# Handovers between the stages of an eight-core transformer kernel: rotary tables folded a stage ahead, first FFN norms evicted whole, last transposes deferred

**Trace summary.** One profiled execution on the slowest core, in us unless ns is written; L12 is line 12 of the kernel. 1 busy time (PEld: TensorE's weight loads), 2 busy tenths in 40 slices (PEclk: granted clock), 3 DMA queues, 4 the chain that ended last, 5 costly groups with the idle time before them and its releaser, 6 DMA issues. The chain is left out here.

```text
span 4233.4 us, 80355 instructions; the slowest of 8 cores (4215.6 to 4233.4 us)
## 1 busy us (share of the span) xinstructions
PE 3937.7 (93%) x27712; PEld 1620.6 (38%) x27712; DVE 1520.1 (36%) x2453; ACT 2073.2 (49%) x2913; POOL 980.0 (23%) x855
## 2 busy tenths in 40 slices
PE   6999999999988999689999999969997899999999
PEld 2333333222223333234444444423332344444444
DVE  2433222221115555422323232235555235262623
ACT  2678899999994555422323132125554223231310
POOL 1000000000004654112121211146541122222322
PEclk9999999999998999899999999989998999999999
DMA  6221110101213233485555555432334856555542
GB/s 119 61 59 33 41 51 21 41 12 41 51 51 105 86 115 117 104 179 93 137 78 152 76 136 85 107 110 84 118 116 106 187 93 164 83 172 83 162 73 90
DMA packets 209628, 401.50 MB, mean 95 GB/s; under 512 B 52064, under 2 KB 87008, under 8 KB 207968
## 3 DMA queue, kind: packets, MB, share of 16 engines
q1 hardware_dynamic: 149088, 271.56, 19.6%
q0 software_dynamic: 60160, 124.81, 19.5%
HBM read 420.15 MB, written 100.93 MB: 123 GB/s over the span
## 5 line engine op out<-in xcount | busy, mean ns | idle before, releaser
L446 ACT ACTIVATE a_pt<-ps_s 128x1024 bf16<-128x1024 f32 (+1 forms) x1088 | 1038.9, 999 | 162.8 <-PE ps_s L377 92.1
L1462 PE MATMUL ps_s<-c_hn,mem_a 128*128 128x512 bf16 x3712 | 826.8, 381 | 8.4 <-DMA mem_a<-w 8.3
L1462 PEld LDWEIGHTS ps_s<-c_hn,mem_a 128*128 128x128 bf16 x3712 | 364.0, 98 | 450.1 <-issue 18.5
L1033 ACT ACTIVATE b_pt<-ps_s 128x1024 bf16<-128x1024 f32 (+1 forms) x304 | 307.3, 1011 | 359.1 <-PE ps_s L942 359.1
L371 PE MATMUL ps_s<-a_qt,a_kt 64*128 64x512 bf16 (+3 forms) x2304 | 418.7, 368 | 56.1 <-ACT a_pt L446 52.6
L1568 ACT ACTIVATE c_glu<-ps_s,small 128x512 f32<-128x512 f32 x224 | 154.0, 689 | 594.8 <-PE ps_s L1462 594.7
L1307 POOL DMA_DIRECT2D mem_a<-w x344 | 182.8, 535 | 1076.4 <-PE ps_s L1462 762.8
L1634 DVE SCALAR_TENSOR_TENSOR c_h<-ps_s,small,c_glu 128x512 bf16<-128x512 f32 (+1 forms) x240 | 180.3, 751 | 635.6 <-PE ps_s L1462 585.2
L1462 PE MATMUL ps_z<-c_hn,mem_a 128*128 128x512 bf16 x1792 | 405.1, 379 | 0.0
L1475 PE MATMUL ps_s<-c_w,c_h 128*128 128x512 bf16 x1760 | 386.1, 379 | 0.0
L398 PE MATMUL ps_z<-a_pt,a_vt 128*32 128x512 bf16 (+3 forms) x4608 | 328.5, 367 | 0.4
(11 more groups left out here) (145 smaller groups left out, 4437.5 us busy)
## 6 DMA issues: line engine op xcount, KB each, us to landing
mem_a<-w POOLq DMA_DIRECT2D x344, 256.0 KB, 4.7
b_xr<-x SPq DMA_DIRECT2D x64, 512.0 KB, 8.5
x<-b_xr SPq DMA_DIRECT2D x64, 512.0 KB, 3.1
mem_b<-x SPq DMA_DIRECT2D x128, 256.0 KB, 5.0
c_y<-x SPq DMA_DIRECT2D x64, 512.0 KB, 4.6
a_y<-resid SPq DMA_DIRECT2D x32, 512.0 KB, 7.1
x<-a_y SPq DMA_DIRECT2D x32, 512.0 KB, 2.9
mem_b<-xT SPq DMA_DIRECT2D x32, 512.0 KB, 9.0
```

The costliest lines, as they stand in the source:

```text
L446: s.activation(pt[:, it % 4, :, lo:512], ps_s[it % 2][:, :, lo:512], AF.Exp, scale=0.125).then_inc(e_done, 1)
L1033: s.activation(pt[:, it % 4, :, lo:512], ps_s[:, :, lo:512], AF.Exp, scale=8.0).then_inc(e_done, 1)
L1462: inst = t.matmul(ps[n % 6][:, :], w1_s[:, w % NW, c, :], hn[:, c, h * 512:(h + 1) * 512], start=(c == 0), stop=(c == NC - 1))
```

**Starting point.**

| | before |
|---|---|
| time, median of 3 runs | 4240.74 us (4236.2 to 4244.33) |
| the profiled execution's own time | 4234.93 us |
| its span on the slowest core (of eight) | 4233.4 us (4215.6 to 4233.4) |
| granted TensorE clock, by core | 0.977 to 0.980 |
| busy: PE (TensorE matmul) | 3937.7 us, 93% |
| busy: ACT (ScalarE) | 2073.2 us, 49% |
| busy: DVE (VectorE) | 1520.1 us, 36% |
| busy: POOL (GpSimd) | 980.0 us, 23% |

**Computes.**

```python
x = layernorm(x + attn(x))          # outer: 16 heads of 64, 8 KV groups, causal, 4096 x 4096
x = layernorm(x + inner(x))         # inner: two layers, each:
    h = shift_token(x)              #   right half of the columns comes from the row before
    q, k, v = split(h @ wqkv)       #   8 heads of 64
    q = l2norm(q) * q_scale; k = l2norm(k) * k_scale
    q, k = rotary_xpos(q, k)        #   q*cos*s + rotate_half(q)*sin*s; k the same with 1/s
    x = x + local_attention(8*q, k, v) @ wo   # windows of 512 and the window before, causal
    h = shift_token(x)
    h = (h - mean(h)) / sqrt(var(h) + 1e-5) * ln_g + ln_b
    a, g = split(h @ w1 + b1)       #   2 x 2730 columns
    x = x + (a * gelu(g)) @ w2 + b2
```

**Modification.** Four things, in both layers where they apply. The rotary tables move into the shared buffer mem_c, and the rotated tiles (t1) to a buffer of their own; table 0 and the scales are loaded in the stage before and GpSimd folds them there, so that only table 1 and the two selector matrices are loaded at the stage's start. The first FFN block's tiles leave PSUM in one operation of 128 x 1024 with no scale, and GpSimd then applies gain and bias in place in SBUF, eight operations per tile; the FFN's first products wait for GpSimd's count. The statistics of those tiles are taken one step earlier, and the load of the bias b2 moves behind them, to the first load of y. In p30, the transpose of the last output tile of blocks 0 to 2 moves behind the first four products of the next block.

```diff
 # p1, GpSimd and SyncE, last block
                 after.load_weights(g)
+                after.fold_first(g)
...
                 after.load_x(sy, 0)
+                sy.wait_ge(f_done, unit_done("W", NQB - 2, 7))
+                after.load_first(sy)
                 sy.wait_ge(pv_done, NR)
                 after.load_constants(sy)
 # new, shared by the stages
+def p2_tables(mem):
+    return mem["C"][:, :].bitcast(F32).rearrange("p (i s n) -> p i s n", i=2, s=4)
+
+def p2_load_table(sy, shared, mem, dr, tb):
+    sy.dma_start(p2_tables(mem)[:, tb % 2, :, :], dr["tabs"][:, :, tb * 512:(tb + 1) * 512]
+                 ).then_inc(shared[f"tab_in{tb % 2}"], 16)
+
+def p2_load_scales(sy, shared, mem, dr):
+    sy.dma_start(mem["sc"][dr["layer"]][:, :], dr["sc"]).then_inc(shared["sc_in"], 16)
+
+def p2_fold_table(g, shared, mem, dr, tb):
+    tabs = p2_tables(mem)
+    g.wait_ge(shared["sc_in"], 16)
+    g.wait_ge(shared[f"tab_in{tb % 2}"], 16 * (tb // 2 + 1))
+    for i in range(4):
+        g.tensor_scalar(tabs[:, tb % 2, i, :], tabs[:, tb % 2, i, :],
+                        mem["sc"][dr["layer"]][:, i:i + 1], None, ALU.mult
+                        ).then_inc(shared["tab_set"], 1)
 # inner attention
-    t1 = mem["C"][:, :].bitcast(F32).rearrange("p (m n) -> p m n", m=8)
-    tabs = sb("tabs", [128, 2, 4, 512], F32)
+    tabs = p2_tables(mem)
+    t1 = sb("t1", [128, 8, 512], F32)
...
-    first_h = start[NQB - 2] + 3
+    first_h = start[NQB - 2] + 2
...
-        g.wait_ge(con_in, 48)
         for tb in range(NQB):
-            fold(tb)
+            if tb >= 1:
+                p2_fold_table(g, shared, mem, dr, tb)
             for m in range(8):
                 rotate(tb, m)
+        for i in range(3):
+            after.first_scale(g, i)
 
     def load_constants(sy):
-        sy.dma_start(sc[:, :], dr["sc"]).then_inc(con_in, 16)
-        for tb in range(2):
-            sy.dma_start(tabs[:, tb, :, :], dr["tabs"][:, :, tb * 512:(tb + 1) * 512]
-                         ).then_inc(tab_in[tb], 16)
         sy.dma_start(sel[:, :, :], dr["sel"]).then_inc(con_in, 16)
         sy.dma_start(selb[:, :, :], dr["selb"]).then_inc(con_in, 16)
...
         load_x(sy, 1)
+        load_tab(1)
...
-            if first_h <= it < first_h + 32 and (it - first_h) % 4 == 0:
+            if first_h <= it < first_h + 32 and (it - first_h) % 4 == 1:
                 after.rstd(s, (it - first_h) // 4)
...
-                elif (it - first_h) % 4 == 1:
+                elif (it - first_h) % 4 == 2:
                     after.norm(v, (it - first_h) // 4, ph)
 # FFN
-    hb = sb("hb", [128, 2, D], BF16)
+    hb = mem["C"][:, 0:2048].rearrange("p (i n) -> p i n", i=2)
...
         for n in range(NW):
             load_w1(n)
+        for i in range(3, NT):
+            first_scale(g, i)
         before.attention_over(g)
...
             if q == 0:
-                t.wait_ge(hn_s, 2 * (h + 1))
-                t.wait_ge(hn_v, 2 * (h + 1))
+                t.wait_ge(hn_set, 4 * (h + 1))
...
                 if q == 0 and j == 0:
                     before.last_units()
+                if q >= 1 and j == 0 and not final:
+                    turn("x", q - 1, NT - 1)
...
-            if not final:
+            if not final and q == NB - 1:
                 turn("x", q, NT - 1)
...
     def first_out(e, i, bank, done):
-        for c in range(NC):
-            out, part = hn[:, c, i * 128:(i + 1) * 128], src[:, c * 128:(c + 1) * 128]
-            if i % 2 == 0:
-                inst = e.activation(out, part, AF.Identity, scale=gb[:, 0, c:c + 1],
-                                    bias=gb[:, 1, c:c + 1])
-            else:
-                inst = e.tensor_scalar(out, part, gb[:, 0, c:c + 1], gb[:, 1, c:c + 1],
-                                       ALU.mult, ALU.add)
-        inst.then_inc(hn_s if i % 2 == 0 else hn_v, 1)
+        src = bank[:, :].bitcast(BF16).rearrange("p (c j) -> p c j", c=NC)
+        out = hn[:, :, i * 128:(i + 1) * 128]
+        first_out.before.turned_in(e, i)
+        if i % 2 == 0:
+            e.activation(out, src, AF.Identity).then_inc(hn_s, 1)
+        else:
+            e.tensor_copy(out, src).then_inc(hn_v, 1)
+
+    def first_scale(g, i):
+        g.wait_ge(con_in, 32)
+        first_turned(g, i)
+        for c in range(NC):
+            part = hn[:, c, i * 128:(i + 1) * 128]
+            inst = g.tensor_scalar(part, part, gb[:, 0, c:c + 1], gb[:, 1, c:c + 1],
+                                   ALU.mult, ALU.add)
+        inst.then_inc(hn_set, 1)
 # the program, end of layer 0 (p30)
                 p30.on_gpsimd(g, p20, lambda e: p2_load_weights(e, shared[1], mem, la[1]))
+                p2_fold_table(g, shared[1], mem, la[1], 0)
...
-                p30.on_sync(sy, p20, lambda e: p2_load_x(e, shared[1], mem, dr["xT3"], 0))
+                p30.on_sync(sy, p20, lambda e: (p2_load_x(e, shared[1], mem, dr["xT3"], 0),
+                                                p2_load_scales(e, shared[1], mem, la[1]),
+                                                p2_load_table(e, shared[1], mem, la[1], 0)))
```

More of the change, by code:

```diff
@@ L637, in p2_plan @@
     return steps, start, parts, QK + V + SS + [IB[m] for m in (0, 4, 1, 5, 2, 6, 3, 7)]
+def p2_tables(mem):
[13 more added lines that the diff above has]
+                        ).then_inc(shared["tab_set"], 1)
 def p2_shared_semaphores(nc, layer):
-    names = ("wq_in", "wv_in", "wo_in", "x_in0", "x_in1")
+    names = ("wq_in", "wv_in", "wo_in", "x_in0", "x_in1", "sc_in", "tab_in0", "tab_in1", "tab_set")
     return {n: nc.alloc_semaphore(name=f"p2{layer}_{n}") for n in names}
@@ L688, in p2_inner_attention @@
     xs = mem["B"][:, :].rearrange("p (i c n) -> p i c n", i=2, c=NC)
-    t1 = mem["C"][:, :].bitcast(F32).rearrange("p (m n) -> p m n", m=8)
-    tabs = sb("tabs", [128, 2, 4, 512], F32)
-    sc = sb("sc", [128, 4], F32)
+    tabs = p2_tables(mem)
+    t1 = sb("t1", [128, 8, 512], F32)
     sel = sb("sel", [128, 8, 128], BF16)
@@ L715, in p2_inner_attention @@
     con_in = sem("con_in")
-    tab_in = [sem(f"tab_in{i}") for i in range(2)]
-    tab_set = sem("tab_set")
+    tab_set = shared["tab_set"]
     xr_in = [sem(f"xr_in{i}") for i in range(4)]
@@ L765, in unit_done, with on_gpsimd @@
         return unit_no[kind, tb, i] + 1
[L767 to L772, removed]
+    def on_gpsimd(g, before, after):
         def rotate(tb, m):
@@ L814, in load_tab @@
                 sy.wait_ge(rot_done, 8 * (tb - 1))
-            sy.dma_start(tabs[:, tb % 2, :, :], dr["tabs"][:, :, tb * 512:(tb + 1) * 512]
-                         ).then_inc(tab_in[tb % 2], 16)
+            p2_load_table(sy, shared, mem, dr, tb)
         def load_res(tb, i):
@@ L898, in unit @@
                 if c0 == 0:
-                    t.wait_ge(con_in, 48)
+                    t.wait_ge(con_in, 32)
                 for m in range(c0, c1):
@@ L1166, in p2_inner_attention @@
     ph.load_x, ph.load_constants = load_x, load_constants
+    ph.load_first = lambda sy: (p2_load_scales(sy, shared, mem, dr),
+                                p2_load_table(sy, shared, mem, dr, 0))
+    ph.fold_first = lambda g: p2_fold_table(g, shared, mem, dr, 0)
     ph.on_gpsimd, ph.on_sync, ph.on_tensor = on_gpsimd, on_sync, on_tensor
@@ L1248, in p3_inner_ffn @@
     con_in = sem("con_in")
+    b2_in = sem("b2_in")
     h_in = [sem(f"h_in{i}") for i in range(NH)]
@@ L1264, in p3_inner_ffn @@
     hn_v = sem("hn_v")
+    hn_set = sem("hn_set")
     h2_zero = sem("h2_zero")
@@ L1328, in on_gpsimd @@
             g.dma_start(w2_s[:, n:n + 2, :], dr["w2"][:, n:n + 2, :]).then_inc(w2_in, 16)
-        g.wait_ge(con_in, 48)
+        g.wait_ge(b2_in, 16)
         for q in range(NB):
@@ L1357, in load_y @@
             sy.wait_ge(yb_set, n - NY + 1)
+        if n == 0:
+            sy.dma_start(b2r[:, :], dr["b2"]).then_inc(b2_in, 16)
         sy.dma_start(y[:, n % NY, :], x_in_d[1 + n * 128:129 + n * 128, :]
@@ L1375, in load_first @@
         sy.dma_start(b1c[:, :, :], dr["b1"]).then_inc(con_in, 16)
-        sy.dma_start(b2r[:, :], dr["b2"]).then_inc(con_in, 16)
     def on_sync(sy, before, after_w1):
@@ L1522, in first_out @@
     def first_out(e, i, bank, done):
-        src = bank[:, :].bitcast(BF16)
-        e.wait_ge(con_in, 48)
+        src = bank[:, :].bitcast(BF16).rearrange("p (c j) -> p c j", c=NC)
+        out = hn[:, :, i * 128:(i + 1) * 128]
         first_out.before.turned_in(e, i)
-        for c in range(NC):
-            out, part = hn[:, c, i * 128:(i + 1) * 128], src[:, c * 128:(c + 1) * 128]
-            if i % 2 == 0:
-                inst = e.activation(out, part, AF.Identity, scale=gb[:, 0, c:c + 1],
-                                    bias=gb[:, 1, c:c + 1])
-            else:
-                inst = e.tensor_scalar(out, part, gb[:, 0, c:c + 1], gb[:, 1, c:c + 1],
-                                       ALU.mult, ALU.add)
-        inst.then_inc(hn_s if i % 2 == 0 else hn_v, 1)
+        if i % 2 == 0:
```

(24 more changed lines are left out.)

**Predicted.** The prediction took TensorE, starving at the handovers and ending last, as the bound. Gains of 21 + 3 + 9 + 8 = 41 us gave 4200 us, range 4183 to 4220.

**After the run.** New time over old: 0.9866, so faster.

The changed kernel took 4182.95 us (median of four executions, 4173.40 to 4191.76) against 4238.85 us for the kernel before: a ratio of 0.9866, 95% interval 0.9836 to 0.9896, faster by 55.9 us. Executions in which four of the cores ran over 1% longer at a lower granted clock are left out of every time here, and in the profiled execution (4191.76 us) cores 4 to 7 still stood at a granted clock of 0.81 for some 100 us inside the second inner attention, which no other kernel's trace shows, so stretches of that attention are read from cores 0 to 3.

The account below looks back on a forecast made before the run.

Parts of the forecast that it names:

- Tables: Inner attention starts: table 0 loaded and folded before the barrier saves some 21 us in the second, about 3 in the first.
- Tails of both attentions: ScalarE's norm evictions between exponentials, four tiles per layer: 1.9 us each is 15 us, counted as 9, some being hidden.
- First FFN: Transposes at three block ends wait 8.5 us for the eviction; deferred behind the next block's first products, 8 us gained.
- The sum: Whole kernel: gains of 21 + 3 + 9 + 8 = 41 us, so 4200 us.
- The feared loss: FFN's first products: late GpSimd scaling delays both layers by more than 41 us, about 4260 us; slower given 0.03.

**Why the prediction was right in direction and short in size.**

The change made the kernel 1.3% faster (4238.85 to 4182.95 us) because TensorE no longer starves where one stage hands over to the next. The largest single gain is the rotary table of layer 1: folded a stage ahead, it shortens the start of that inner attention from 60.6 to 39.6 us, and with the tables alone put back to the start that stretch took 60.2 us again. The tails of the two attentions, where the first FFN tiles are evicted between the exponentials, together gave 28.4 us, and the block ends of the first FFN 12.2. These two gave more than was forecast, because with a wait of TensorE there also went a stretch of lower clock (a third of the whole gain is matmuls that ran faster), and because in the tails TensorE also waited for the evictions themselves, 11.3 us before and 1.0 after, which the forecast did not count.

- Tables, forecast 21 us in layer 1 and 3 in layer 0: measured 21.0 and 3.4. Right, with its reason: VectorE now starts 0.71 us after the first copied projection, and with the tables alone put back it was 21.9 us behind again. The attention behind gave none of it back (443.2 us with the tables put back, 442.2 to 444.3 in two kernels that kept them early).
- Tails of both attentions, forecast 9 us together: measured 28.4 (12.7 and 15.7; the latter is 13.9 on the same four cores). This is the term that failed most, in its size and in its wait. The forecast let each of ScalarE's four evictions per layer, 1.9 us shorter, shorten TensorE's wait for the exponential behind it. That happened at single places (3.43 us became 1.54), but not in the sum: over the whole span the waits for exponentials and for the tile whose load is late were 62.1 us before and 61.4 after. What went is what the forecast did not count: TensorE's waits for the PSUM bank that an eviction empties, 11.3 us before and 1.0 after, its wait for a key tile that stood behind an eviction (2.10 us, now 0.68) and the statistics on VectorE, 2.2 us in each tail before and none after on cores 0 to 3, and the lower clock. With the eight-piece evictions alone put back the attentions took 7.8 and 6.8 us longer; with the statistics alone put back a step, 0.6 and 4.4 us; with both, 458.6 and 454.4 us, about the kernel before (457.9 and 456.8). So whole evictions are the main part, and the earlier statistics, which the forecast did not price, the smaller.
- First FFN, forecast 8 us for three waits of 2.8 us: measured 12.2. The mechanism was right and its size was off: with the transposes alone put back to the block ends the FFN took 15.0 us longer, and with the same waits filled with matmuls only 7.9. The waits themselves are 8.7 us (2.8 to 3.1 each), and some 5 us more is the lower clock after them. The FFN with the transposes put back (964.5 us) was 2.8 us longer than the one before the change (961.7), within the spread of its own cores (955.3 to 967.0).
- The sum: 41 us forecast, 55.9 measured, and 61.5 by stages. On cores 0 to 3 of the two profiles, the two starts, the two tails (from 300 us after the first score product) and the two FFNs lost 60.6 us on the mean (read from TensorE's busy time in those stretches of each core): 40.6 us of TensorE standing still and 20.0 us of TensorE busy. The matmuls are the same, so the 20.0 us are matmuls that ran faster; the granted clock of the tails rose from 0.86 to 0.90, and 14.5 of the 20.0 us are there. The step that failed was to price each removed wait at its own length ("8.5 us for the eviction ... that is 8 us"), and so to put the clock behind it at nothing. That the 40.6 us of standing still are so near the forecast 41 is luck: they are 19.9 in the starts against 24 forecast, 11.5 in the tails against 9, and 11.0 in the first FFN against 8, less 1.8 that the second FFN lost.
- That the lower clock follows from a wait is shown in the FFN, where filling the waits kept it at 1.00. In the tails no run filled the waits; there the runs show only that whole evictions alone brought less standing still and faster matmuls together (5.2 and 7.1 us in layer 0).
- Of ScalarE's evictions the Trainium skill, ScalarE: Activation LUTs, What ACT_TABLE_LOAD costs, gives 186 ns plus 0.833 ns per element for an activation with immediate scale and bias; by it 1024 elements are 1.04 us in one operation, an estimate from that page. The trace agrees with 1.02 us.
- The feared loss, GpSimd's scaling late for the FFN's first products, did not come: it takes 4.0 us a tile beside the attention, and no FFN product waited for it on any core.

One wait stays and grew: the seventh tile's load lands late in the tail, and TensorE stood 12.3 us behind it on core 0, where it was 7.4 us in the kernel before; the rest of the tail became shorter and the load did not keep up. With the statistics a step later it waited 11.4 us for the same load, behind ScalarE. What would bring that load forward was not tried.

**What to carry to other kernels.**

Look at the first instructions after each handover: a constant that needs a load and a fold can be made ready in the stage before if the engine that folds it has time there, as GpSimd had here. Price a wait of TensorE by the wait and the lower clock after it; here three waits of 8.7 us in all cost 15.0 us when they were put back. Where a wait can't be removed, unused matmuls in it kept the clock here and saved about half of the cost. When a shorter operation is to remove waits, list every wait that it ends, by what TensorE waits for, and ask which wait comes next: here a late load took back what the exponentials gave.

**What the runs showed of the hardware.**

In the kernel with the transposes put back, after 3.10 us of standing still the granted clock was 0.66 over the next 5 us, a mix of the levels of 1.2 and 2.4 GHz, while TensorE was busy in all of it; with the same wait filled it stayed at 1.00, the level of 2.4 GHz. The Trainium skill, TensorE: Matmul & The Clock Gate, What's actually happening, says that "the default state is throttled, and activity releases the throttle"; the two traces agree. Not every such wait was followed by a dip: at 4 of the 24 block ends of that kernel's eight cores the granted clock over the 110 us around stayed at 1.00; on core 1, the third block's end had 2.8 us of idle and 1.00, the first two had 0.98.
